# The last attention unit's hand-over: separate denominator products, a halved copy, one projection and one copy moved

### What does this kernel compute?

```python
# x: (1, 2048, 128), 16 heads of 8 dims, latent size 64
query = heads((x @ Wd_q + b) @ Wu_q + b) + heads(rope((x @ Wd_q + b) @ Wq_r + b))
key   = heads((x @ Wd_kv + b) @ Wu_k + b) + heads(rope(x @ Wk_r + b))
value = heads((x @ Wd_kv + b) @ Wu_v + b)
attn  = softmax(query @ key.T / sqrt(16 + 64 + 64))
x = layernorm(x + (attn @ value) @ Wo + b)
# feed-forward: rows of x and of weight quantised in blocks of 32 to an fp6 (e2m3) grid
x = layernorm(x + dequant(quant(x)) @ dequant(quant(weight)).T + bias)
```

### What was edited?

The product of unit 7's sums with `wo_last` becomes two for each half: one with the 2 denominator columns into a bank of its own, then one with the other 256. ScalarE copies unit 7's sums in two halves, and each half's products wait for their own half. `project_out(0)` is issued ahead of the product of step 62 in place of behind it. The copy of unit 6's sums goes from ScalarE (after the exponentials of step 57) to VectorE (between its first division and the weight's quantisation). VectorE's inverses, additions and the first operation of the layer norm take an order by halves, and the bias product of the feed-forward stands behind the wait for `x1`.

```diff
@@ -285,6 +285,7 @@
         dve_step, wq_ready = sem("dve_step"), sem("wq_ready")
         bias_added, wo_full, x1_ready = sem("bias_added"), sem("wo_full"), sem("x1_ready")
         partial_read, last_full = sem("partial_read"), sem("last_full")
+        last_den_full = sem("last_den_full")
         xd_ready, xd_turned, xdT_ready, ffn_full = sem("xd_ready"), sem("xd_turned"), sem("xdT_ready"), sem("ffn_full")
         y_ready, y_stored = sem("y_ready"), sem("y_stored")
         eps_set, var_ready, root_ready = sem("eps_set"), sem("var_ready"), sem("root_ready")
@@ -330,6 +331,7 @@
 
         WO_BANK = DEN_BANK, NUM_BANK = (R0 + 2, R0 + 3)
         LAST_BANK = (0, 1)
+        LAST_DEN_BANK = (R0 + 1, PVB)
         W_BANK = R0
 
         def sums_units(job):
@@ -697,8 +699,13 @@
                 def project_last():
                     pe.wait_ge(out_evac, NP)
                     for t in range(QT):
-                        pe.matmul(bank(LAST_BANK[t])[:, 0:LAST_COLS], outT[:, NP - 1, t * P:(t + 1) * P], wo_last,
-                                  start=True, stop=True).then_inc(last_full, 1)
+                        if t:
+                            pe.wait_ge(out_evac, NP + t)
+                        half = outT[:, NP - 1, t * P:(t + 1) * P]
+                        pe.matmul(bank(LAST_DEN_BANK[t])[:, 0:2], half, wo_last[:, 2 * P:LAST_COLS], start=True,
+                                  stop=True).then_inc(last_den_full, 1)
+                        pe.matmul(bank(LAST_BANK[t])[:, 0:2 * P], half, wo_last[:, 0:2 * P], start=True,
+                                  stop=True).then_inc(last_full, 1)
 
                 def opening_work(i):
                     if i == 0:
@@ -778,8 +785,8 @@
                         sum_denominators(1)
                     if j == TAIL + 8:
                         sum_numerators(1)
+                project_out(0)
                 product_v(STEPS - 2)
-                project_out(0)
                 product_v(STEPS - 1)
                 project_out(1)
                 project_last()
@@ -789,9 +796,8 @@
                 pe.wait_ge(rows_loaded, 16 * 2)
                 pe.wait_ge(ones_row_set, 1)
                 for t in range(QT):
+                    pe.wait_ge(x1_ready, t + 1)
                     pe.matmul(bank(PVB + t)[:, 0:P], ones_row[:], brow_sb[0:1, 1, :], start=True, stop=False)
-                for t in range(QT):
-                    pe.wait_ge(x1_ready, t + 1)
                     pe.matmul(bank(PVB + t)[:, 0:P], ident, x1[:, t * P:(t + 1) * P], start=False, stop=False)
                 for t in range(QT):
                     pe.wait_ge(xd_ready, t + 1)
@@ -899,11 +905,13 @@
                 for i in range(FIRST_E, LAST):
                     for j in exps_at(i):
                         exponentials(j)
-                        if j % 8 == 1 and j > 1:
+                        if j % 8 == 1 and 1 < j < 8 * LAST_UNIT:
                             evacuate(j // 8 - 1)
                     if i in SIDE:
                         side(*SIDE[i])
-                evacuate(NP - 1)
+                act.wait_ge(pv_done, STEPS)
+                for t in range(QT):
+                    act.copy(outT[:, NP - 1, t * P:(t + 1) * P], ps[:, PVB, t * P:(t + 1) * P]).then_inc(out_evac, 1)
                 act.wait_ge(eps_set, 1)
                 act.activation(first_root[:], zeros[:, 0:1], ACT.Sqrt, bias=eps_col[:])
                 act.wait_ge(w_turned, 1)
@@ -1056,6 +1064,8 @@
                 turn_max(LAST_UNIT)
                 place_last()
                 divide(0)
+                dve.wait_ge(pv_done, 8 * LAST_UNIT)
+                dve.tensor_copy(outT[:, LAST_UNIT - 1, :], ps[:, PVB, 0:SQ]).then_inc(out_evac, 1)
                 dve.wait_ge(wf_loaded, 16)
                 for k in range(QUANT_STEPS):
                     if k == QUANT_STEPS // 2:
@@ -1074,8 +1084,8 @@
                 def cut(ap, h):
                     return ap[:, h * P:(h + 1) * P]
 
-                def norm(k, number, src, dst, done):
-                    for h in range(QT):
+                def norm(k, number, src, dst, done, halves=range(QT)):
+                    for h in halves:
                         half = cut(src, h) if src is not None else bank(PVB + h)[:, 0:P]
                         if src is None and k == 0:
                             dve.wait_ge(ffn_full, h + 1)
@@ -1106,16 +1116,26 @@
                     dve.tensor_tensor(cut(r1, h), bank(WO_BANK[h])[:, 0:P], cut(xres, h),
                                       ALU.add).then_inc(partial_read, 1)
 
-                for h in range(QT):
+                def invert_last(h):
+                    dve.wait_ge(last_den_full, h + 1)
+                    step(h, dve.reciprocal(last_inv[:, h, :], bank(LAST_DEN_BANK[h])[:, 0:2]))
+
+                def add_last(h, g):
+                    chain.need(done_at[h])
                     dve.wait_ge(last_full, h + 1)
-                    step(h, dve.reciprocal(last_inv[:, h, :], bank(LAST_BANK[h])[:, 2 * P:LAST_COLS]))
-                for g in range(2):
-                    for h in range(QT):
-                        chain.need(done_at[h])
-                        dve.wait_ge(partial_read, h + 1)
-                        step(h, dve.scalar_tensor_tensor(cut(r1, h), bank(LAST_BANK[h])[:, g * P:(g + 1) * P],
-                                                         last_inv[:, h, g:g + 1], cut(r1, h), ALU.mult, ALU.add))
-                for k in range(NORM_STEPS):
+                    dve.wait_ge(partial_read, h + 1)
+                    step(h, dve.scalar_tensor_tensor(cut(r1, h), bank(LAST_BANK[h])[:, g * P:(g + 1) * P],
+                                                     last_inv[:, h, g:g + 1], cut(r1, h), ALU.mult, ALU.add))
+
+                invert_last(0)
+                add_last(0, 0)
+                invert_last(1)
+                add_last(0, 1)
+                add_last(1, 0)
+                norm(0, 0, r1, x1, x1_ready, (0,))
+                add_last(1, 1)
+                norm(0, 0, r1, x1, x1_ready, (1,))
+                for k in range(1, NORM_STEPS):
                     norm(k, 0, r1, x1, x1_ready)
                 for k in range(QUANT_STEPS):
                     for h in range(QT):
```

### What did one profiled run look like?

How to read it: one execution, slowest core, us unless ns; L and a number is a source line. 1 busy time by engine, 2 the same in 40 slices (tenths; PEclk the granted TensorE clock), 3 DMA queues, 4 the chain that set the end, 5 groups by cost and what they waited for, 6 DMA issues and landing times.

```text
span 123.2 us, 3117 instructions; the slowest of 8 cores (121.8 to 123.2 us)
## 1 busy us (share of the span) xinstructions
PE 112.8 (92%) x1148; PEld 49.5 (40%) x1149; DVE 103.4 (84%) x184; ACT 89.2 (72%) x179; POOL 40.9 (33%) x114
## 2 busy tenths in 40 slices
PE   6999998999899999999999999998998979999930
PEld 2376353567333334233333334433333434464520
DVE  4047788998799979899999899999999897759962
ACT  4036466451999899899999999999989999861030
POOL 7701905503225023885792502502740010100000
PEclk9999999999999999999999999999999999999995
DMA  4894432436587140000003220000000000000001
GB/s 103 187 261 139 131 88 77 135 102 174 177 221 196 46 109 11 0 0 5 0 0 58 73 69 0 5 0 0 5 3 0 5 0 0 5 0 0 3 0 43
DMA packets 4997, 7.49 MB, mean 61 GB/s; under 512 B 962, under 2 KB 3346, under 8 KB 4982
## 3 DMA queue, kind: packets, MB, share of 16 engines
q1 hardware_dynamic: 4982, 7.29, 22.3%
HBM read 5.75 MB, written 1.53 MB: 59 GB/s over the span
## 4 chain that ended last, share of the span: by engine, by line
PE 61%; ACT 18%; DVE 13%; issue 5%; DVEq 0%; ACTq 0%
PE ps L647 19%; ACT probs L857 12%; PE ps L630 11%; PE ps L596 10%; DVE pmax L960 4%; PE ps L440 4%; PE ps L491 3%; PE ps L459 3%; PE ps L550 2%; PE ps L543 2%; ACT outT L868 1%; PE ps L677 1%; PE ps L446 1%; ACT KS L826 1%; ACT k_wide L822 1%
## 5 line engine op out<-in xcount | busy, mean ns | idle before, releaser
L960 DVE TENSOR_REDUCE pmax<-ps 128x2 f32<-128x1024 f32 x64 | 75.0, 1217 | 5.4 <-PE ps L596 5.0
L857 ACT ACTIVATE probs<-ps 128x512 f32<-128x512 f32 x128 | 67.4, 608 | 3.0 <-PE ps L630 2.7
L647 PE MATMUL ps<-probs,VS 128*9 128x256 f32 x512 | 38.5, 381 | 2.0 <-ACT outT L868 2.0
L630 PE MATMUL ps<-QS,KS 51*128 51x256 bf16 x256 | 34.8, 272 | 1.2 <-ACT probs L857 0.6
L596 PE MATMUL ps<-KS,QS 51*128 51x512 bf16 x128 | 34.9, 383 | 0.5 <-ACT KS L826 0.2
L630 PEld LDWEIGHTS ps<-QS,KS 51*128 51x128 bf16 x256 | 13.8, 94 | 27.7 <-issue 10.5
L1221 POOL COPY QS<-mrows 3x64 bf16<-3x64 bf16 x52 | 11.9, 229 | 10.4 <-DVE mrows L974 7.8
L647 PEld LDWEIGHTS ps<-probs,VS 128*9 128x9 f32 x512 | 8.4, 88 | 15.9 <-ACT probs L857 10.1
L596 PEld LDWEIGHTS ps<-KS,QS 51*128 51x128 bf16 x128 | 10.1, 93 | 7.7 <-DVE pmax L960 3.8
L440 PE MATMUL ps<-warm 128*128 128x512 bf16 x37 | 10.7, 454 | 1.0 <-DVE warm L926 1.0
L1207 POOL TENSOR_TENSOR mparts<-negm,zeros 128x4 bf16<-128x4 f32 x7 | 1.5, 214 | 25.9 <-DVE negm L967 25.9
(11 more groups left out here) (142 smaller groups left out, 107.4 us busy)
## 6 DMA issues: line engine op xcount, KB each, us to landing
k_parts<-k_bf SPq DMA_DIRECT2D x8, 120.0 KB
KS<-k_parts SPq DMA_DIRECT2D x10, 96.0 KB
KS<-k_parts SPq DMA_DIRECT2D x10, 64.0 KB
late_sb<-w_late SPq DMA_DIRECT2D x1, 579.5 KB, 11.1
x_sb<-xT SPq DMA_DIRECT2D x2, 256.0 KB, 5.2
x_sb<-xT SPq DMA_DIRECT2D x1, 512.0 KB, 8.4
tab_sb<-tables SPq DMA_DIRECT2D x1, 512.0 KB, 5.1
KS<-k_parts SPq DMA_DIRECT2D x10, 32.0 KB
```

The costliest lines, as they stand in the source:

```text
L630: mm = pe.matmul(bank(b)[:, half * SQ:(half + 1) * SQ], KS[rows, unit, kb * P:(kb + 1) * P], QS[rows, unit, :], start=True, stop=True)
L647: mm = pe.matmul(ps[tile * QUAD:tile * QUAD + VW, PVB, 0:SQ], VS[:, 2 * pairs + half, 2 * unit + g, :], probs[:, j % PROBS, g, half * SQ:( ...
L857: act.activation(probs[:, j % PROBS, g, :], bank(b), ACT.Exp, scale=INV_TEMP).then_inc(ring_read, 1)
L960: dve.tensor_reduce(pmax[:, unit % 2, 2 * qt:2 * qt + 2, kc], ps[:, b:b + 2, :], AX.X, ALU.max).then_inc(r_used, 1)
```

### How long did it take before?

| | |
|---|---|
| median time, three runs | 124.74 us (124.28 to 125.03) |
| profiled execution, its own time | 124.95 us |
| its span, slowest core (fastest core) | 123.2 us (121.8) |
| PE busy | 112.8 us, 92% |
| VectorE busy | 103.4 us, 84% |
| ScalarE busy | 89.2 us, 72% |
| GpSimd busy | 40.9 us, 33% |
| granted TensorE clock by core | 0.982 to 0.994 |

### What did the forecast say?

One chain was taken to bound the kernel, mostly TensorE until 109.9 us, then VectorE. Minus 0.3 us (copy of unit 6), 0, 0 and net minus 0.15 sum to minus 0.45: 124.3 us, range 123.8 to 124.9.

### What happened to the run time?

Run time stayed within half a per cent, down by 0.48%.

The changed kernel takes 124.35 us (median of 10 runs, 123.75 to 124.61), the kernel before beside it 124.84 us (10 runs). The ratio is 0.9952, with a 95% interval of 0.9939 to 0.9965: 0.60 us less, between 0.44 and 0.76. It was forecast at 124.3 us.

What follows compares the result with a forecast made beforehand.

Steps and rivals of the forecast that it cites:

- The main cause: At 101.45 us TensorE has waited 0.36 us for ScalarE's copy of unit 6; moving it to VectorE gives minus 0.3 us.
- faster by over 0.5%: Forecast outcome for the whole kernel's time, given a chance of 0.35.
- within 0.5%: Forecast outcome for the whole kernel's time, given a chance of 0.56.
- Where the projection stands: Putting the projection ahead of step 62 removes no TensorE work in a stretch without gaps: 0.
- The forecast's other fear: At the projection ahead of step 62, TensorE stalls for GpSimd's bias addition, expected to end near 105.9 us, just ahead.
- The copy in halves: Unit 7's whole copy ends at 108.69 us, under the projection holding TensorE until 108.89 us, so halving gives 0.
- The denominators' own products: At the last products, two passes of 2 columns, bound by loading weights, cost TensorE 0.2 us each: plus 0.4 us.
- VectorE behind the last product: After the last product VectorE has two additions ahead of it, no longer an inverse and four: minus 0.55 us.
- the pair: Separate denominator products, plus 0.4 us, with VectorE's shorter work behind the last product, minus 0.55: net minus 0.15 us.
- What shortens either shortens the kernel one for one: From the row maxima's end to the output, one chain: mostly TensorE until 109.9 us, then VectorE's short operations.

### Why was the prediction right, and which of its steps missed?

The forecast was 124.3 us after 124.74 (minus 0.45); 124.35 us was measured, 0.60 us less than before by the ratio (0.44 to 0.76), and 0.46 us less by the trace's stretch from the last row maximum to the final scaling (24.92 to 24.46 us). The main cause was named rightly. That the total came so close is luck: several terms missed and cancelled. The forecast also gave chances to "faster by over 0.5%" and "within 0.5%"; the interval (0.35% to 0.61% faster) lies on both sides of that line and decides for neither.

**The main cause.** TensorE waited 0.36 us for ScalarE to copy unit 6's sums, because ScalarE had queued them behind its exponentials, and VectorE was free to do it. With that copy moved alone the kernel took 124.54 us where the one before took 124.98 (ratio 0.9962, interval 0.9949 to 0.9974), and the stretch fell by 0.40 us. With everything else of the change and the copy back on ScalarE it took 124.84 us (ratio 0.9990) and the stretch fell by 0.07 us. The forecast named this cause and put it at minus 0.3 us; it was 0.41 at the first product of the last unit (101.45 to 101.04 us). Besides the idle 0.36 us, that product now starts 0.04 us before the row of the scores ahead of it ends (101.08 us). VectorE's copy cost it nothing: its idle time before the second division fell from 0.57 to 0.16 us, and the division started 0.40 us earlier.

**Where the projection stands: predicted 0, measured about minus 0.2.** The step read "a stretch without gaps" as TensorE having no time to win. With the projection put back behind step 62 the stretch grew from 24.46 to 24.66 us. A busy row hides such a loss: before, 24 products of the values in a row took 1.67 us. Sixteen took 1.05 and eight 0.62, so eight more add 0.43, and 24 would be 1.48. The weight load in their midst was released late, by ScalarE's exponentials. That the late load is the cause is argued from the rows and not shown: with half of step 61's exponentials left out, those of step 62 came no earlier, and its product still took 0.62 us. The forecast's other fear, that GpSimd's bias addition would be late, did not come true: it ended at 105.70 us, TensorE reached the projection at 106.03.

The Trainium skill, TensorE: Matmul & The Clock Gate, section "Architectural detail: the array is 16× 32×32, not 1× 128×128", says that TensorE's queue can pull weight loads ahead of matmuls in flight. The trace agrees: before the change the last products' loads start at 108.74 us, 0.15 us before the projection ahead of them ends in the chain.

**The copy in halves: predicted 0, read from the rows as minus 0.12.** The step saw that the whole copy ended under the projection, and stopped there. But the first weight load of the last products starts 0.05 us after the copy that it needs (108.69 to 108.74 us with the whole copy, 108.03 to 108.08 with halves and the products joined), so half a copy lets it start 0.25 us before the projection's end and not 0.15. With the copy in halves and the denominators in one product with the rest, the last products took 0.88 us; with the whole copy they took 1.00. No run had the halved copy alone.

**The denominators' own products: predicted plus 0.4, measured plus 0.44.** They take 0.13 and 0.12 us, and the wide products behind them 0.54 us each, 1.32 us in all against 0.88 joined. What they were to give in return is less than they cost: with them joined again and all else of the change kept, VectorE's first inverse came 0.25 us later, yet the last statistics started 0.07 us earlier. VectorE's first addition needs the wide product too, and waited 0.37 us for it in the changed kernel. The kernel with joined products took 124.20 us (ratio 0.9932, 0.9919 to 0.9946), where the whole change gave 0.9952; the stretch was 24.16 us and not 24.46.

The Trainium skill, TensorE: Matmul & The Clock Gate, section "LDWEIGHTS (loading the stationary operand)", has a load's time go by its columns and not by its rows. The trace agrees: the load of a 1x128 block took 182 ns, of a 128x128 block 188 ns, and ahead of only two columns of work the load was still 190 ns.

**VectorE behind the last product: predicted minus 0.55, measured minus 0.42.** The forecast left two additions behind the last product where an inverse and four additions had been. From the end of the last product to the end of the first norm's statistics it was 111.53 - 109.89 = 1.64 us, and is 110.84 - 109.62 = 1.22 us. This gain and the cost above belong together. With joined products and the same order by halves it was 110.80 - 109.22 = 1.58 us: the order without the separate products gave 0.06 us of this interval, and the other 0.36 us were there only because the last products took 0.44 us longer. The step forecast minus 0.15 us for the pair (0.4 less 0.55); it came to plus 0.02 (0.44 less 0.42).

**"What shortens either shortens the kernel one for one": missed, plus 0.23.** The forecast had VectorE alone hold the end behind the last product, and gave no price to the new order of the bias and `x1` products. VectorE's part, the layer norm and the quantisation, did stay as long, and its values for the transposes came 0.69 us earlier (116.91 to 116.22 us). The transposed copy came only 0.46 us earlier (117.61 to 117.15 us). TensorE held it back, with 26 filler products (their results are never read) and then four products in an alternating order that took 1.66 us where the old order took 1.28. With both bias products ahead of both products of `x1` again the stretch went to 24.23 us and the time to 124.22 us (ratio 0.9941, 0.9928 to 0.9953). Fewer fillers should also bring TensorE there earlier; no run tried it.

The terms of the trace add up: minus 0.41 for the copy of unit 6, minus 0.18 for the projection, plus 0.32 for the last products (0.44 less 0.12), minus 0.42 on VectorE, plus 0.23 at the transposes: minus 0.46 us.

### What carries over to other kernels?

When the engine that holds the chain waits for a small copy, look first at what the copying engine was doing meanwhile; a free engine is worth the whole wait. When one engine's string gets shorter, look at the queue that was only just behind it: fillers and small products that ended 0.4 us ahead of their need can become the end of the kernel. An early input helps an operation only if it was the last one missing: here the inverse came 0.25 us earlier, and the addition behind it waited for the other product. A full busy row is no proof that order is free: compare the length of n products in a row with that of fewer, and see who released the weight loads.

### What did the runs show of the hardware that was not expected?

- Two fp32 products of one row and two of 128 rows took 1.66 us when they alternated and 1.28 us when like stood by like (four instructions of a kind in 0.64 us, two in 0.41). That is 0.19 us for each of the two further changes. The waits are not the reason: the faster order has a wait between the products of `x1` as well. What in TensorE costs it was not taken apart.
- A weight load that was released late, by ScalarE's exponentials, went with 0.19 us more once (24 products in 1.67 us and not 1.48), without any idle time in the row of the matmuls. That the load is what costs them is argued from the rows.
